# Attention's steady loop: the weighted-values unit placed directly behind the score units, the row unit behind it

## The chip, the cores and the metric

The kernel runs on one core of a Trainium2 chip. A core has five engines that matter here: TensorE (PE, matmuls; PEld is its weight load, which overlaps the matmuls), VectorE (DVE), ScalarE (ACT), GpSimd (POOL) and SyncE (SP, which issues DMAs). Each takes its own instructions in order and waits for the others on semaphores. The metric is device time of one execution in microseconds (us), lower is better. Matmul operands come from SBUF, results go to PSUM.

## What is computed

The program is two post-norm layers: attention and a mixture of experts, then a linear attention block and a second mixture. The change lies in the first attention alone, which is (2 sequences of 1024 tokens, width 128, 16 heads of 8):

```
q, k, v = x @ Wq, x @ Wk, x @ Wv
latent_kv = (k + v) @ W_down_kv
k_rec, v_rec = latent_kv @ W_up_k, latent_kv @ W_up_v
scores = clip(einsum('bhqd,bhkd->bhqk', qh, kh) * scale)
scores = clip(scores * decay[|i - j|])
attn = softmax(scores, axis=-1)
out = einsum('bhqk,bhkd->bhqd', attn, vh)
x = layernorm(x + out @ Wo)
```

## The kernel before

Attention handles 32 heads (2 sequences by 16), four to a group. A head is walked in 8 steps, one per tile of 128 keys; step = 8m + t is tile t of head m, and 256 steps make up the loop over `LAST` at the end of TensorE's program. In one step TensorE issues:

- two score units S (`score_unit`, L567 for the matmul): the scores of tile t against 1024 queries, in two halves of 512, into three rotating PSUM tiles `score`. At t = 0 a late unit (`score_late`, L578) makes the 32 by 32 diagonal blocks of all 8 tiles. `free_score` waits until ScalarE has read the tile used three units earlier.
- a row unit R (`row_unit`, L461): the same products, without the shift, for a tile `LEAD` = 15 steps further on, into one of two PSUM tiles `row`. VectorE reduces each to a maximum (L964, `junk`, `top`); `free_row` waits until VectorE is through with the row before last. The last of the 256 row units is issued in step 240.
- a weigh unit W (`weigh`, L596): the exponentials `prob` of a tile, `WEIGH_LAG` = 5 steps back, times the values, summed over a head's tiles in `out_ps`. `weighs_at` says which: one tile per step, except in a group's first head (m = 4, 8, ..., 28, called a leader here), where step t = 5 has none and t = 6 has two, as `out_ps` must be copied out between groups.
- at t = 2 a small transpose `turn_neg` (L500) of the next head's maxima, and once per group, at t = 7, the transposes `turn_out` (L535), which go to a row buffer and wait for one like a row unit.

ScalarE takes the exponential of each score half (L724). GpSimd adds the late diagonal blocks into `prob` (L873): four additions after tile 3 and four after tile 7 of each head. W waits for these (`added`): tile 0 of a head is weighed at t = 5 and needs the additions after tile 3; tile 4 is weighed at t = 1 of the next head and needs those after tile 7. At t = 1 GpSimd also splits the row maxima of the next head (L800 to L806), which `turn_neg` turns. VectorE's `reach` (L997) runs once the last of these is done.

TensorE's order within a step is written out by hand in the lines that the diff touches: S, S, (late), R, W, then `turn_neg` or `turn_out`. The same lists `slots_at` and `weighs_at` number the semaphore values on the other engines; no number depends on the order of R against W.

Of the kernel before, what the change touches and what calls it, by code (L numbers as in the profile page):

```python
# [131 lines left out]
def attention(nc, mem, dram, io):  # L132
# [3 lines left out]
    with ExitStack() as ctx:  # L136
# [99 lines left out]
        def unit(m, tile, part):  # L236

            return score_at["tile", m, 2 * tile + part]
# [9 lines left out]
        def leads_group(m):  # L248

            return m > 0 and m % GH == 0  # L250

        def weighs_at(step):

            m, t = divmod(step - WEIGH_LAG, SB)
            if leads_group(m):
                tiles = {0: (), 1: (0, 1)}.get(t, (t,))
            else:
                tiles = (t,)
            return [(m, tile) for tile in tiles] if 0 <= m < NH else []
# [4 lines left out]
        def slots_at(step):  # L264

            n = step + LEAD
            if n < NR:
                yield "row", n  # L270
            if step >= GH * SB and step % (GH * SB) == OUT_AT:
                yield "out", step // (GH * SB) - 1
            if step == STEPS - LEAD + VERDICT_AT:
                yield "verdict", 0
# [137 lines left out]
        def _(pe):  # L412
# [83 lines left out]
            def turn_neg(m):  # L496

                out = free_score(neg_unit(m))
                pe.wait_ge(neg_chain, NEG_STEPS * (m + 1))
                pe.transpose(out[0:NPART * SB, 0:P // 2].bitcast(BF16),  # L500
                             neg_parts[:, m % 2, :, :], ident_b[:, :]).then_inc(score_ready, 1)
# [17 lines left out]
            def row_unit(n):  # L519

                m, t = n // SB, n % SB
                tile, h = of_head(m)
                rows_loaded(n)
                out = free_row(slot_at["row", n])
                for half in range(2):
                    last = by_columns(out[:, half * HALF:(half + 1) * HALF], tile[0:KR, 0, 0, h, t * P:(t + 1) * P],
                                      tile[0:KR, 0, 1, h, half * HALF:(half + 1) * HALF])
                last.then_inc(row_ready, 1)

            def turn_out(g):  # L530

                out = free_row(slot_at["out", g])
                pe.wait_ge(o_copied, g + 1)
                for n in range(4):
                    last = pe.transpose(out[:, n * P:(n + 1) * P], o_t[:, n * P:(n + 1) * P], ident[:, :])  # L535
                last.then_inc(row_ready, 1)

            def add_extents():

                out = free_row(slot_at["verdict", 0])  # L540
                pe.wait_ge(ones_in, 1)
                pe.wait_ge(squared, 4)
                pe.wait_ge(reached, 4)
                pe.matmul(out[0:1, 0:8], ones[:, :], extent[:, :], start=True, stop=True).then_inc(row_ready, 1)

            def score_unit(m, t, part):

                tile, h = of_head(m)
                at, begin, end = t * P, part * HALF, (part + 1) * HALF
                if t == 0 and part == 0:  # L550
                    pe.wait_ge(stacks_in[1][m // 2 % 4], (m // 8 + 1) * LOADS * 16)
                    if m < 2 * GH and m % 2 == 0:
                        pe.wait_ge(masks_in[m // 2], 64)
                    pe.wait_ge(neg_in[m % 2], (m // 2 + 1) * 32)
                out = free_score(unit(m, t, part))
                below, above = (lambda c: (1, begin, at + c, KX)), (lambda c: (0, at + c + SUB, end, KX))
                if end <= at:
                    pieces = [lambda c: (1, begin, end, KX)]
                elif begin > at:
                    pieces = [lambda c: (0, begin, end, KX)]  # L560
                else:
                    pieces = [below, lambda c: (0, at + c, at + c + SUB, KM), above]
                for piece in pieces:
                    for c in range(0, P, SUB):
                        half, a, b, rows = piece(c)
                        if a < b:
                            last = pe.matmul(out[c:c + SUB, a - begin:b - begin], tile[0:rows, half, 1, h, at + c:at + c + SUB],  # L567
                                             tile[0:rows, half, 0, h, a:b], start=True, stop=True)
                last.then_inc(score_ready, 1)

            def score_late(m):

                tile, h = of_head(m)
                out = free_score(late_unit(m))
                for t in range(SB):
                    for c in range(0, P, SUB):
                        at = t * P + c
                        last = pe.matmul(out[c:c + SUB, t * SUB:(t + 1) * SUB], tile[0:KM, 1, 1, h, at:at + SUB],  # L578
                                         tile[0:KM, 1, 0, h, at:at + SUB], start=True, stop=True)
                last.then_inc(score_ready, 1)  # L580

            def weigh(m, t):

                g, h = m // GH, m % GH
                if t == 0 and h == 0:
                    pe.wait_ge(v_staged, 2 * (g + 1))
                    if g:  # L590
                        pe.wait_ge(o_copied, g)
                pe.wait_ge(added, 2 * GH * m + GH * (t // 4 + 1 + (m == NH - 1 and t >= 6)))
                pe.wait_ge(score_read, unit(m, t, 1) + 1)
                moving = prob[:, t, :].rearrange("p (w c q) -> p w c q", w=2, q=P)
                for c in range(4):
                    last = pe.matmul(out_ps[32 * c:32 * c + 32, h // 2 * (S // 4):(h // 2 + 1) * (S // 4)],  # L596
                                     v_aug[g % 3][:, t, h, :], moving[:, :, c, :],
                                     start=(t == 0 and h == 0), stop=(t == SB - 1 and h == GH - 1), skip_group_check=True)
                last.then_inc(weighted, 1)

            pe.wait_ge(values_set, 3)
            for step in range(LAST):
                m, t = step // SB, step % SB
                if step < STEPS:
                    for part in range(2):
                        score_unit(m, t, part)
                    if t == 0:
                        score_late(m)
                slots = list(slots_at(step))
                if slots and slots[0][0] == "row":  # L610
                    row_unit(slots.pop(0)[1])
                for head, n in weighs_at(step):
                    weigh(head, n)
                if t == NEG_AT and m + 1 < NH:
                    turn_neg(m + 1)
                for kind, n in slots:
                    if kind == "out":
                        turn_out(n)
                    else:
                        add_extents()  # L620
# [1869 lines left out]
```

## Time and profile before

| | |
|---|---|
| median of three runs | 883.4 us (882.27 to 884.43) |
| the profiled execution | 878.61 us, of which the span from first to last instruction is 877.1 us |
| TensorE busy | 731.4 us, 83% of the span |
| VectorE busy | 585.2 us, 67% |
| ScalarE busy | 479.3 us, 55% |
| GpSimd busy | 301.0 us, 34% |
| granted TensorE clock, mean | 0.908 of 2.4 GHz |

A timeline row has the start in us, the duration in us, engine, line, operation, what is written and read, and how many instructions were merged into the row; in square brackets stand the idle time of the engine just before and what ended it. A matmul's recorded duration includes the time until its result is out and overlaps that of the next, so the pace of TensorE is read from the distance of starts, not from durations. Attention's steady loop lies between about 54 and 416 us.

### The profile page before, as it was taken

How to read it: one execution, taken by the hardware profiler on the slowest of the kernel's cores; microseconds unless marked ns; L12 is line 12 of the kernel's file. 1: busy time of each engine (PE TensorE's matmuls, PEld its weight loads, DVE VectorE, ACT ScalarE, POOL GpSimd, SP SyncE). 2: the span in 40 equal slices, each digit the busy share in tenths (PEclk: the TensorE clock that was granted, in tenths of full speed). 3: DMA queues.
4: the chain of work that ended last, by engine and by line, in shares of the span. 5: the costliest groups of instructions: out<-in, count | busy, mean ns of one | idle time of the engine just before them, and what ended most of it. 6: DMA issues, size and time to landing. Idle time of an engine off the chain costs nothing. (4 is left out here: it accounts for less than half of the span.)

```text
span 877.1 us, 28517 instructions
## 1 busy us (share of the span) xinstructions
PE 731.4 (83%) x11905; PEld 474.0 (54%) x11905; DVE 585.2 (67%) x1341; ACT 479.3 (55%) x1011; POOL 301.0 (34%) x597
## 2 busy tenths in 40 slices
PE   6989999999999999997529849999995993129990
PEld 3546566666666566654418736666663562016770
DVE  2788889898989889982643234767677445753434
ACT  4748978787888888886224544445442332012222
POOL 2566644343434343434016613412120000025542
PEclk9999999999999999999758959999998996558995
DMA  6544453322212221000671128000000004001104
GB/s 193 165 113 114 107 139 96 96 59 59 59 58 59 58 58 32 4 5 3 206 223 47 41 87 288 1 2 1 2 2 1 0 1 145 3 13 42 41 25 149
DMA packets 41616, 61.37 MB, mean 70 GB/s; under 512 B 11364, under 2 KB 22317, under 8 KB 41488
## 3 DMA queue, kind: packets, MB, share of 16 engines
q1 hardware_dynamic: 37274, 51.01, 20.2%
q0 software_dynamic: 2304, 4.74, 1.9%
q10 hardware_dynamic: 1910, 3.80, 1.4%
q8 instruction: 95, 1.56, 0.7%
q14 instruction: 33, 0.27, 0.1%
HBM read 44.19 MB, written 15.07 MB: 68 GB/s over the span
## 5 line engine op out<-in xcount | busy, mean ns | idle before, releaser
L964 DVE CUSTOM_DVE_ANT_0 junk<-row,rest 128x1024 bf16<-128x1024 f32 x256 | 311.8, 1224 | 40.8 <-PE row L461 22.5
L724 ACT ACTIVATE prob<-score 128x512 f32<-128x512 f32 x512 | 276.2, 598 | 66.9 <-PE score L567 65.5
L873 POOL TENSOR_TENSOR prob<-prob,prob_late 32x128 f32<-32x128 f32 (+1 forms) x260 | 118.3, 455 | 175.7 <-ACT prob L724 161.0
L567 PE MATMUL score<-stack 75*32 75x512 bf16 (+13 forms) x3968 | 168.0, 277 | 2.6 <-DMA stack<-neg_rows 1.7
L596 PE MATMUL out_ps<-prob,v_aug 128*32 128x256 f32 x2048 | 157.1, 381 | 5.4 <-POOL prob L873 5.1
L461 PE MATMUL row<-stack 72*32 72x512 bf16 x1928 | 149.3, 379 | 0.9 <-issue 0.9
L567 PEld LDWEIGHTS score<-stack 75*32 75x32 bf16 (+1 forms) x3968 | 105.4, 96 | 67.0 <-ACT prob L724 7.8
L596 PEld LDWEIGHTS out_ps<-prob,v_aug 128*32 128x32 f32 x2048 | 63.8, 110 | 53.8 <-POOL prob L873 13.2
L2115 PE MATMUL outs<-vm_w,mixed 128*64 128x256 f32 x512 | 61.8, 382 | 1.1 <-ACT mixed L2233 1.1
L1544 PE MATMUL up_ps<-rows_t,up_w 128*128 128x320 f32 (+1 forms) x192 | 60.3, 441 | 1.3 <-DVE rows_t L1775 1.2
L2092 POOL TENSOR_TENSOR sums<-sums,gathered 128x128 f32<-128x128 f32 x62 | 28.2, 455 | 90.2 <-ACT gathered L2207 84.0
L461 PEld LDWEIGHTS row<-stack 72*32 72x32 bf16 x1928 | 52.2, 95 | 12.4 <-issue 1.8
L1865 POOL DMA_INDIRECT rows_in<-rows,owner x36 | 35.1, 974 | 64.9 <-DVE owner L1772 54.6
L1877 POOL DMA_INDIRECT results<-rows_out,owner x36 | 35.8, 993 | 39.1 <-DVE rows_out L1789 32.9
L2115 PEld LDWEIGHTS outs<-vm_w,mixed 128*64 128x64 f32 x512 | 38.3, 137 | 18.7 <-issue 6.2
L2226 ACT ACTIVATE squares<-outs 128x256 f32<-128x256 f32 x60 | 18.2, 390 | 54.0 <-PE outs L2115 54.0
L1616 ACT ACTIVATE acted<-up_ps 128x320 f32<-128x320 f32 x32 | 14.0, 437 | 57.7 <-PE up_ps L1544 57.7
L1544 PEld LDWEIGHTS up_ps<-rows_t,up_w 128*128 128x128 f32 x192 | 35.0, 203 | 11.2 <-issue 4.4
L2263 DVE TENSOR_REDUCE o_mean<-squares 128x4 f32<-128x512 f32 x32 | 20.5, 681 | 28.5 <-ACT squares L2226 27.5
L2115 PE MATMUL work<-h_t,a_w 128*64 128x128 f32 x512 | 33.2, 284 | 2.8 <-ACT gathered L2207 2.8
L2115 PEld LDWEIGHTS work<-h_t,a_w 128*64 128x64 f32 x512 | 29.6, 142 | 9.4 <-ACT mixed L2233 9.2
L1852 POOL MEMSET ones<- 128x128 bf16 x2 | 0.4, 204 | 92.4 <-POOLq L2294 73.2
(320 smaller groups left out, 1029.8 us busy)
## 6 DMA issues: line engine op xcount, KB each, us to landing
stack<-parts_dram SPq DMA_DIRECT2D x32, 288.0 KB
stack<-parts_dram SPq DMA_DIRECT2D x96, 96.0 KB
parts_dram<-prob SPq DMA_DIRECT2D x12, 256.0 KB
parts_dram<-spare SPq DMA_DIRECT2D x12, 256.0 KB
results<-x_tok SPq DMA_DIRECT2D x12, 256.0 KB, 3.7
up_w<-in_L_ffn_w_dram SPq DMA_DIRECT2D x1, 2048.0 KB, 9.4
rows<-x_tok SPq DMA_DIRECT2D x8, 256.0 KB, 3.9
y<-results SPq DMA_DIRECT2D x8, 256.0 KB, 4.3
```

The costliest lines, as they stand in the source:

```text
L461: last = pe.matmul(out[c:c + 32, :], keys[:, c:c + 32], queries, start=True, stop=True)
L567: last = pe.matmul(out[c:c + SUB, a - begin:b - begin], tile[0:rows, half, 1, h, at + c:at + c + SUB], tile[0:rows, half, 0, h, a:b], star ...
L596: last = pe.matmul(out_ps[32 * c:32 * c + 32, h // 2 * (S // 4):(h // 2 + 1) * (S // 4)], v_aug[g % 3][:, t, h, :], moving[:, :, c, :], st ...
L724: act.activation(prob[:, t, w * HALF:(w + 1) * HALF], score[n % NS][:, :], ACT.Exp).then_inc(score_read, 1)
L873: pool.tensor_tensor(own, own, late, ALU.add).then_inc(added, 1)
L964: dve.tensor_tensor_reduce(junk[:, slot % 2, :], row[slot % 2][:, :], rest[:, S - P - t * P:2 * S - P - t * P], 1.0, LOWEST, ALU.mult, ALU ...
L1544: last = pe.matmul(up_ps[n % 2][j][:, 0:cap], w_up[:, j, e, c * P:(c + 1) * P], rows_t[:, e * cap:(e + 1) * cap], start=True, stop=True)
L1865: pool.indirect_dma_start(rows_in[:, t, :], None, rows[:, :], bass.IndirectOffsetOnAxis(owner[:, 1, t:t + 1], 0)).then_inc(r_in[t], 16)
L1877: pool.indirect_dma_start(results[:, :], bass.IndirectOffsetOnAxis(owner[:, 0, t:t + 1], 0), rows_out[:, t, :], None, bounds_check=K * T - ...
L2092: pool.tensor_tensor(sums[:, n % 2, j, :], before, gathered[:, j, :], ALU.add).then_inc(summed, 1)
L2115: last = pe.matmul(out[c:c + HC], stationary[:, c:c + HC], moving, start=start, stop=stop)
L2263: last = dve.tensor_reduce(mean[:, n % 2, of], squares[:, of, :], AX, ALU.add)
```

## The change

In each step the loop over `weighs_at` is moved ahead of the row unit. Nothing is added or removed; all other engines keep their programs.

```
                 slots = list(slots_at(step))
+                for head, n in weighs_at(step):
+                    weigh(head, n)
                 if slots and slots[0][0] == "row":
                     row_unit(slots.pop(0)[1])
-                for head, n in weighs_at(step):
-                    weigh(head, n)
                 if t == NEG_AT and m + 1 < NH:
                     turn_neg(m + 1)
```

## Rows read from the trace of the kernel before

**Rows 1.** Busy time by stretch; columns named in the first line, PEclk is granted clock.
```profile
core 0: us, PE busy (x) PEld busy (x) DVE busy (x) ACT busy (x) POOL busy (x), PEclk, DMA share, GB/s
60.00:70.00 10.00, 9.50 (x246) 6.00 (x246) 8.74 (x16) 7.85 (x17) 7.43 (x14) 1.00 0.37 95
...
160.00:210.00 50.00, 49.89 (x1275) 30.43 (x1271) 45.07 (x76) 41.72 (x83) 19.76 (x54) 1.00 0.25 68
...
400.00:405.00 5.00, 4.37 (x106) 2.67 (x110) 0.00 (x0) 2.78 (x6) 1.62 (x5) 0.71 0.02 3
405.00:410.00 5.00, 5.00 (x118) 2.97 (x110) 0.00 (x0) 4.57 (x11) 1.81 (x5) 0.94 0.01 3
```

**Rows 2.** Waits from 60 to 450 us: who waited for whom, total us, times, longest.
```profile
PEld out_ps L596 <- POOL prob L873: 13.2, 27, 3.3
```

**Rows 3.** Timeline, all engines: tile 7 of head 17 to t = 2 of head 18.
```profile
255.00 0.63 PE L567 MATMUL score<-stack 75*32 75x512 bf16 x15
...
256.67 2.02 POOL L873 TENSOR_TENSOR prob<-prob,prob_late 32x128 f32<-32x128 f32 x4 [3.73 <-ACT prob L724]
...
257.90 0.64 PE L567 MATMUL score<-stack 75*32 75x128 bf16 x16
...
258.36 0.62 PE L461 MATMUL row<-stack 72*32 72x512 bf16 x8
...
258.79 0.62 PE L596 MATMUL out_ps<-prob,v_aug 128*32 128x256 f32 x8
```

**Rows 4.** The same timeline: additions after tile 3 of head 17, units of t = 5.
```profile
250.91 2.02 POOL L873 TENSOR_TENSOR prob<-prob,prob_late 32x128 f32<-32x128 f32 x4 [1.78 <-ACT prob L724]
...
252.81 0.61 PE L461 MATMUL row<-stack 72*32 72x512 bf16 x8
...
253.24 0.62 PE L596 MATMUL out_ps<-prob,v_aug 128*32 128x256 f32 x8
```

**Rows 5.** Timeline, end of the loop: a weigh unit that waits, no row unit left.
```profile
391.05 2.03 POOL L873 TENSOR_TENSOR prob<-prob,prob_late 32x128 f32<-32x128 f32 x4 [3.73 <-ACT prob L724]
...
393.14 0.64 PE L596 MATMUL out_ps<-prob,v_aug 128*32 128x256 f32 x8 [0.21 <-POOL prob L873]
...
393.59 0.64 PE L567 MATMUL score<-stack 75*32 75x256 bf16 x16
```

**Rows 6.** Timeline, end of the loop: weigh units directly behind score units.
```profile
395.92 0.62 PE L567 MATMUL score<-stack 75*32 75x512 bf16 x15
...
396.36 0.61 PE L596 MATMUL out_ps<-prob,v_aug 128*32 128x256 f32 x8
```

**Rows 7.** Timeline of head 0: the additions after tile 3 and their weigh unit.
```profile
59.19 2.03 POOL L873 TENSOR_TENSOR prob<-prob,prob_late 32x128 f32<-32x128 f32 x4 [0.18 <-ACT prob L724]
...
61.33 0.64 PE L596 MATMUL out_ps<-prob,v_aug 128*32 128x256 f32 x8 [0.33 <-issue]
```

**Rows 8.** Timeline of a leader, head 8: additions, t = 6, and the turn at t = 7.
```profile
149.34 2.03 POOL L873 TENSOR_TENSOR prob<-prob,prob_late 32x128 f32<-32x128 f32 x4 [1.78 <-ACT prob L724]
...
152.41 0.60 PE L461 MATMUL row<-stack 72*32 72x512 bf16 x8
...
152.84 1.04 PE L596 MATMUL out_ps<-prob,v_aug 128*32 128x256 f32 x16
...
153.07 1.22 DVE L964 CUSTOM_DVE_ANT_0 junk<-row,rest 128x1024 bf16<-128x1024 f32 x1
...
155.13 0.66 PE L535 MATMUL row<-ident,o_t 128*128 128x128 f32 x4
```

**Rows 9.** Timeline, head 18: last split of the row maxima and its transpose.
```profile
259.87 0.20 POOL L806 TENSOR_TENSOR neg_parts<-top_left,neg_parts 128x8 bf16<-128x8 f32 x1
...
260.54 0.22 PE L500 MATMUL score<-ident_b,neg_parts 128*24 128x128 bf16 x1
```

**Rows 10.** Timeline, end of the loop: VectorE's reach beside GpSimd's additions for head 30.
```profile
394.59 1.22 DVE L997 CUSTOM_DVE_ANT_0 junk<-y 128x1024 bf16<-128x1024 f32 x1 [1.28 <-POOL neg_parts L806]
...
396.05 4.53 POOL L873 TENSOR_TENSOR prob<-prob,prob_late 32x128 f32<-32x128 f32 x4 [1.59 <-ACT prob L724]
```

More of the change, by code:

```diff
@@ L609, in _ @@
                 slots = list(slots_at(step))
+                for head, n in weighs_at(step):
+                    weigh(head, n)
                 if slots and slots[0][0] == "row":
                     row_unit(slots.pop(0)[1])
-                for head, n in weighs_at(step):
-                    weigh(head, n)
                 if t == NEG_AT and m + 1 < NH:
```

## The prediction, made before the changed kernel was run

> **What bounds the kernel now.** I read the table of stretches first: in the steady loop TensorE is busy 49.89 of 50 us at a granted clock of 1.00, VectorE 45.07, ScalarE 41.72, GpSimd 19.76 [rows 1]. So TensorE sets the pace of this stage, and an idle moment of TensorE lengthens it by as much. The pace shows in the distance of starts: row unit R at 252.81, weigh unit W at 253.24, 0.43 us for a unit [rows 4]. What matters is then the slack of every wait of TensorE. The list of waits has W waiting for GpSimd's additions, 13.2 us in 27 cases, in the row of weight loads [rows 2]: these are loads that came late ahead of a matmul that was mostly still on time. I therefore went through the timeline and compared, for each group of additions, its end with the start of the W that needs it, and with the start of the R that stands ahead of that W, which is the place that W takes over.
>
> **The change, part by part.** No instruction is added or removed, and no DMA moves; on TensorE 8 matmuls of R and those of W change places in steps 5 to 240. Only waits can change.
>
> *Additions after tile 7, needed by W at t = 1.* They end at 256.67 + 2.02 = 258.69; W starts at 258.79, straight behind R of 258.36 [rows 3]; the other heads repeat it. So R's 0.43 us is just what covers the additions. The chain that leads to them starts with the score unit of tile 7 at 255.00 and goes through ScalarE to GpSimd, 3.69 us, and does not depend on R or W; TensorE's work between that score unit and W's place is one R less after the change. W would be reached at 258.36. A W that really waits starts 0.06 us behind the additions (391.05 + 2.03 = 393.08, W at 393.14), and 0.45 us pass until the next unit (393.59) in place of 0.43 [rows 5]. The new wait is 258.69 + 0.06 - 258.36 = 0.39, with the 0.02 a loss of 0.41 us. Behind the waiting W on TensorE's queue now stand R (so VectorE and, behind it, the row maxima) and the next step's S (so ScalarE): all are late by it, and TensorE, having no slack, does not catch up. It concerns heads 0 to 28 (the last R is in step 240) without the seven leaders, 22 times: 22 x 0.41 = 9.0 us.
>
> *Additions after tile 3, needed by W at t = 5.* End 250.91 + 2.02 = 252.93, R at 252.81, W at 253.24 [rows 4]. W has 0.31 us to spare and gives up 0.43: 252.93 + 0.06 - 252.81 = 0.18 us, with the 0.02 0.20. Heads 0 to 29 without the leaders, 23 times: 4.6 us. In the first heads GpSimd has other work and is later: in head 0 the additions end at 61.22 and W starts at 61.33, 0.11 behind [rows 7], which makes the loss up to 0.40 there. For the heads 0 to 7 together I add 0.5 us, between 0 and 7 x 0.20 = 1.4.
>
> *Leaders* (4, 8, ..., 28) lose neither. Their first W stands at t = 6: additions end at 149.34 + 2.03 = 151.37, W at 152.84 [rows 8], 1.47 to spare against 0.43; and the turn of a group's output adds about 0.6 us of TensorE work before t = 1. But R of t = 6 goes behind two weigh units, from 152.41 to about 152.41 + 2 x 0.43 = 153.27. VectorE begins 0.66 later (153.07 - 152.41) and takes 1.22 [rows 8], so that row buffer is free at 155.15 + 0.06 = 155.21, and the turn, at 155.13 now [rows 8], waits some 0.1 us: 7 x 0.1 = 0.7 us.
>
> *The row maxima* end up to 0.43 later as R of t = 0 moves. The split ends at 259.87 + 0.20 = 260.07, its transpose stands at 260.54 [rows 9]: 260.07 + 0.43 + 0.06 = 260.56, a tie, but the transpose itself moves back by the 0.41 of the wait at t = 1. I count nothing; without that cover it costs 0.02 a head.
>
> *Pairs of neighbours.* Does S, W, R issue as fast as S, R, W? W directly behind S is to be seen where no R is left: 395.92 to 396.36, 0.44 us [rows 6], against R behind S, 257.90 to 258.36, 0.46 [rows 3]. R directly behind W does not occur; the nearest is S behind W, 0.45 [rows 5], and W behind R, 0.43 [rows 4]. I take no difference, with bounds of 0.01 us for 236 steps either way: 2.4 us.
>
> *The end of the loop.* The additions for head 30 take 4.53 us where others take 2.02, while VectorE runs its four reach passes from 394.59 on [rows 10, 3]. These start behind the last row's maxima, so relative to the additions they come 0.43 later and can hold the last addition that much longer: 0.3 us, between 0 and 0.43. The Trainium skill (SBUF — State Buffer, SBUF: two separate sides) says that a VectorE operation with two SBUF inputs and a GpSimd operation that reads SBUF hold one pair of ports against each other for a whole instruction. By that rule the last addition would end with the last reach pass, so the sum's 0.3 would be 0.43; the trace's 4.53 against 2.02 agrees with it.
>
> **Sum:** 9.0 + 4.6 + 0.5 + 0.7 + 0.3 = 15.1 us. The profiled execution took 878.6 us (span 877.1 and 1.5 around it) and would take 893.7. It lies 4.8 below the median of the runs, 883.4; on that the forecast is 898.5.
>
> Bounds of what the trace of before doesn't show: the waits at t = 5 may vanish if the additions start earlier behind units that come late (-4.6), the neighbours give 2.4 either way, and a wait may cost up to 0.15 us more if what stands behind it can't be prepared meanwhile (45 x 0.15 = +6.8; rows 5 show 0.02). Ends: 883.4 + 15.1 - 7.0 = 891.5, and 883.4 + 15.1 + 2.4 + 4.6 = 905.5 (two thirds of the 6.8, as the row nearest to it shows almost none).
>
> **Rivals.**
> *Row buffers set the pace* (same). If R waited in truth for VectorE to free a buffer in each step, the new waits would fall into slack that exists. For it: a step is 1.32 us, three units of 0.44, and a VectorE pass of 1.22 with its readout nearly fills it. Against it: VectorE is idle 5 of 50 us, and TensorE 0.1 [rows 1]. Then the time stays at 883.4 within a few tenths. 4%.
> *W fills TensorE's wait ahead of R* (faster). One mechanism: wherever TensorE stands idle before R for a row buffer or a late load, W, whose data are five steps old, could run in that hole. All TensorE idles is what could be won: 0.11 us per 50, some 0.7 over the loop, and 0.5 in the stretch from 60 to 70 [rows 1], so about 1.2 us: 882.2. The sign turns only if the additions end more than 0.39 earlier than the rows say. 3%.
> *The clock falls* (much slower). TensorE gets 45 holes. After a stretch with long waits the granted clock was 0.71, then 0.94 [rows 1], between the levels of 1.2 and 2.4 GHz. At 0.94 for the loop's 330 us the price is 330 x 0.06 = 20 us on top: 918. Against it: with 0.5 us idle in 10 the clock was 1.00 from 60 to 70 [rows 1], and the new holes are of that share. The Trainium skill (TensorE: Matmul & The Clock Gate, A second HAM failure mode: psum-queue depth-cycling) says that short idle times between groups of matmuls in each iteration can make the clock swing; by it this rival would be the likely one, and the stretch from 60 to 70 speaks against it here. 4%.
> *Only the wait at t = 1 appears* (slower, less): 883.4 + 10.5 = 893.9, inside the range. 10%.
>
> **How the numbers follow.** Forecast with its bounds 79%, only t = 1 10%, pace by row buffers 4%, holes filled 3%, clock 4%. The likeliest gives 898.5; 891.5 to 905.5 leaves out the last three and about a tenth of the first. A measurement of this kernel tells 0.2%, 1.8 us, from no change: faster 0.03, same 0.04, slower 0.93.
>
> **What would show it.** Right: in steady heads W of t = 1 and t = 5 starts 0.05 to 0.1 behind the end of the additions with TensorE idle 0.4 and 0.2 ahead of it; a head (eight steps of 1.32 us and the late unit, some 10.9) takes 0.6 us longer; TensorE's busy share in the loop falls from 49.89 of 50 to about 47.3; leaders are unchanged but for 0.1. Wrong: additions ending well before W's new place; idle TensorE ahead of R or S in place of W; a granted clock below 1.00 between 160 and 360 us.

## The result, and the profile after

The changed kernel took 893.25 us (median of 4 runs, 892.65 to 901.29) against 882.84 for the kernel before (4 runs, 877.79 to 884.43): ratio 1.0125, interval 1.0076 to 1.0174. Run again beside more runs of the kernel before, it was 894.92 against 881.15, ratio 1.0177, interval 1.0135 to 1.0219 (the experiment moved_again). The profiled execution took 892.65 us, span 891.1, where that of before took 878.61 and 877.1: 14.0 us more.

The waits of the changed kernel from 60 to 450 us, in the same columns as [rows 2]:

```profile
ACT prob L724 <- PE score L567: 74.2, 184, 4.0
DVE junk L964 <- PE row L461: 39.7, 110, 1.0
...
PEld out_ps L596 <- POOL prob L873: 23.9, 47, 3.6
```

The first two of these rows in the kernel before:

```profile
ACT prob L724 <- PE score L567: 58.5, 183, 3.1
DVE junk L964 <- PE row L461: 20.4, 64, 1.4
```

The weight loads of W now wait 23.9 us for GpSimd in 47 cases; before it was 13.2 in 27 [rows 2]. ScalarE and VectorE, which take what TensorE makes, wait for it longer as well: this is how a stall of the engine that sets the pace looks from outside.

The timeline of the changed kernel, from t = 5 of head 18 to t = 1 and 2 of head 19 (answers to [rows 3, 4, 9]):

```profile
269.91 0.62 PE L567 MATMUL score<-stack 75*32 75x512 bf16 x16
...
270.55 0.16 PEld L596 LDWEIGHTS out_ps<-prob,v_aug 128*32 128x32 f32 x8 [0.22 <-POOL prob L873]
270.56 0.64 PE L596 MATMUL out_ps<-prob,v_aug 128*32 128x256 f32 x8
271.01 0.62 PE L461 MATMUL row<-stack 72*32 72x512 bf16 x8
...
274.43 2.02 POOL L873 TENSOR_TENSOR prob<-prob,prob_late 32x128 f32<-32x128 f32 x4 [3.93 <-ACT prob L724]
...
275.70 0.66 PE L567 MATMUL score<-stack 75*32 75x128 bf16 x16
...
276.50 0.16 PEld L596 LDWEIGHTS out_ps<-prob,v_aug 128*32 128x32 f32 x8 [0.53 <-POOL prob L873]
276.50 0.64 PE L596 MATMUL out_ps<-prob,v_aug 128*32 128x256 f32 x8
...
276.96 0.62 PE L461 MATMUL row<-stack 72*32 72x512 bf16 x8
...
278.12 0.20 POOL L806 TENSOR_TENSOR neg_parts<-top_left,neg_parts 128x8 bf16<-128x8 f32 x1
...
278.71 0.22 PE L500 MATMUL score<-ident_b,neg_parts 128*24 128x128 bf16 x1
```

At t = 1 the additions end at 274.43 + 2.02 = 276.45 and W starts at 276.50, 0.05 behind; from the score unit before it 0.80 us have passed (275.70 to 276.50), where S, W in a step without a wait takes 0.45. At t = 5 it is 0.65 (269.91 to 270.56). The row unit follows 0.46 and 0.45 behind W. The transpose of the row maxima stands 0.4 behind its data (278.32 to 278.71): it waits for nothing, as the wait at t = 1 has pushed it back too. (Behind a leader there is no wait at t = 1, and there the transpose does wait; see the experiments by step.)

A leader, head 8, of the changed kernel (answers to [rows 8]):

```profile
150.96 2.03 POOL L873 TENSOR_TENSOR prob<-prob,prob_late 32x128 f32<-32x128 f32 x4 [1.70 <-ACT prob L724]
...
153.97 1.07 PE L596 MATMUL out_ps<-prob,v_aug 128*32 128x256 f32 x16
...
156.15 0.65 PE L461 MATMUL row<-stack 72*32 72x512 bf16 x8
156.80 0.42 PEld L535 LDWEIGHTS row<-ident,o_t 128*128 128x128 f32 x4 [0.50 <-DVE top L964]
```

No wait for additions (152.99 against 153.97), and the turn now waits for VectorE: it stands 0.65 behind the unit ahead of it.

Busy time in one stretch of the changed kernel, in the columns of [rows 1]:

```profile
160.00:210.00 50.00, 49.44 (x1224) 30.89 (x1220) 43.17 (x73) 39.91 (x80) 18.97 (x55) 1.00 0.23 62
```

The clock stays at 1.00. TensorE's busy time has fallen only from 49.89 to 49.44, but its matmuls in 50 us from 1275 to 1224.

For the loop as a whole I use TensorE's timeline. From the first score unit to the last row unit the kernel before takes 337.3 us (54.09 to 391.42) and the changed one 352.6 (51.74 to 404.37): 15.3 more. From there to the last weigh unit it is 24.0 (to 415.46) and 25.3 (to 429.71): 1.3 more. What lies ahead of the loop was 2.35 us shorter in this execution (the first score unit at 51.74 in place of 54.09), where the change touches nothing.

### The profile page after: what moved, and what is told of

Same layout as the page of the kernel before. It is cut to its first block and busy times, and to the rows that moved or that the text cites. A ratio compares the mean times of both kernels' runs of the same rounds, so it can differ in the third digit from the quotient of the medians.

```text
span 891.1 us, 28517 instructions
## 1 busy us (share of the span) xinstructions
PE 739.8 (83%) x11905; PEld 482.7 (54%) x11905; DVE 585.1 (66%) x1341; ACT 478.7 (54%) x1011; POOL 301.9 (34%) x597
## 5 line engine op out<-in xcount | busy, mean ns | idle before, releaser
L567 PE MATMUL score<-stack 75*32 75x512 bf16 (+15 forms) x3968 | 171.2, 277 | 2.2 <-DMA stack<-neg_rows 1.9
L596 PE MATMUL out_ps<-prob,v_aug 128*32 128x256 f32 x2048 | 162.6, 386 | 10.7 <-POOL prob L873 6.6
L461 PE MATMUL row<-stack 72*32 72x512 bf16 x1928 | 152.5, 379 | 0.0
L567 PEld LDWEIGHTS score<-stack 75*32 75x32 bf16 (+1 forms) x3968 | 108.5, 96 | 65.7 <-ACT prob L724 7.1
L461 PEld LDWEIGHTS row<-stack 72*32 72x32 bf16 x1928 | 60.9, 96 | 39.2
L596 PEld LDWEIGHTS out_ps<-prob,v_aug 128*32 128x32 f32 x2048 | 59.2, 109 | 31.6 <-POOL prob L873 23.9
L1544 PEld LDWEIGHTS up_ps<-rows_t,up_w 128*128 128x128 f32 x192 | 34.8, 202 | 11.2 <-issue 4.4
```

What stands on the lines that cost most here:

```text
L461: last = pe.matmul(out[c:c + 32, :], keys[:, c:c + 32], queries, start=True, stop=True)
L1544: last = pe.matmul(up_ps[n % 2][j][:, 0:cap], w_up[:, j, e, c * P:(c + 1) * P], rows_t[:, e * cap:(e + 1) * cap], start=True, stop=True)
```

## Experiments

Theory: the change costs what TensorE waits at W for GpSimd's additions, and nothing else of weight. Rivals: the order S, W, R costs in each step, by the pace of units or by late rows; or one of the two waits is not there.

**moved_again**: the changed kernel without an edit.

> The changed kernel once more, beside the kernel before on one chip, as the profiles say +15.3 us for the loop up to the last row unit and the two medians only +10.4. Theory (the 45 waits are in every execution; the smaller difference of medians is the spread of the start of the program): +13 to +17 us, ratio 1.015 to 1.019. Rival (something that the one profile doesn't show gives 5 us back): +9 to +11, ratio near 1.0125.

Measured: 894.92 us (892.17 to 901.02) against 881.15, ratio 1.0177 [1.0135, 1.0219], which is 15.6 us of 881.15; the two medians lie 13.8 apart. Its profile has 351.9 us up to the last row unit, 14.6 more than before, where the first had 15.3. The 15 us are there in both profiles; the first medians were of four runs that scatter by several us.

**lag6_moved**: every weigh unit one step later.

```
-WEIGH_LAG = 5
+WEIGH_LAG = 6
```

> The moved order, with WEIGH_LAG 6 in place of 5: every weigh unit comes one step (1.32 us of TensorE work) later, so the additions it needs are done some 0.9 us before it. Theory (weigh units wait for GpSimd's additions): all 45 waits go, the loop up to the last row unit takes what it took before the change (339.0 us from the first score unit to W of step 241, against 353.9 with the change); time 0 to +2 us from the kernel before. Rival (the order S, W, R itself costs, or the late row unit starves VectorE): the loop stays near 354, time +10 to +14 us.

Measured: 882.06 us, ratio to the kernel before 1.0031 [0.9998, 1.0064]; 338.5 us up to the last row unit (54.33 to 392.84). Its waits of W, from 60 to 450 us:

```profile
PEld out_ps L596 <- POOL prob L873: 3.9, 3, 2.6
```

From 47 cases to 3, and of the 15.3 us up to the last row unit 14 are gone, with the moved order kept. The theory stands. What is left there, 1.2 us, is taken up below. The time of this kernel is no measure of the order alone, as the larger lag also shortens the end of the loop (22.4 us in place of 24.0); the control for it is lag6_before, further down.

**moved_but_t1_t5, moved_t1_only, moved_t5_only**: the order chosen by step. Against the kernel before, the first of them has this edit; the others have `ahead = t == 1` and `ahead = t == 5`.

```
                 slots = list(slots_at(step))
+                ahead = t not in (1, 5)
+                if ahead:
+                    for head, n in weighs_at(step):
+                        weigh(head, n)
                 if slots and slots[0][0] == "row":
                     row_unit(slots.pop(0)[1])
-                for head, n in weighs_at(step):
-                    weigh(head, n)
+                if not ahead:
+                    for head, n in weighs_at(step):
+                        weigh(head, n)
```

> W ahead of R in the steps t = 0, 2, 3, 4, 6, 7 of a head; in t = 1 and t = 5, where the additions are needed, R first as before. Theory (only the two waits cost): loop 339 to 340 us, time -0.5 to +1 us from the kernel before, though three quarters of the moves are made. Rival (each moved step costs, about 14 us over 236 steps): three quarters of it, +10 us.

> W ahead of R only in the steps t = 1, which need the additions after tile 7. Theory: 22 waits of 0.41 us, +9.0 us in the loop up to W of step 241, and the end of the loop as with the change (0 to +2); time +9 to +11. Rival (cost per moved step): one eighth of 14, +2 us.

> W ahead of R only in the steps t = 5, which need the additions after tile 3. Theory: 23 waits of 0.20 us and somewhat more in the first heads, +4.6 to +5.1 us in the loop; time about +5. Rival (cost per moved step): +2 us; rival (these waits vanish): 0.

Measured: 883.77 us, ratio 1.0015 [0.9984, 1.0046], without the two steps; 891.8, ratio 1.0118 [1.0069, 1.0166], with t = 1 alone; 882.88, ratio 1.0032 [0.9996, 1.0068], with t = 5 alone, whose +0.3% cannot be told from none by the times (1.4 us between the medians, where about 5 had been expected). In the profiles it can: its loop up to the last row unit takes 342.0 us (54.47 to 396.46), 4.7 more than before and as expected. For all of these kernels the pace can be compared further back in the loop. It repeats from group to group, so I read it from the last split of row maxima in head 17 to that in head 21, four heads with one leader among them. On GpSimd's timeline these are, for the kernel before:

```profile
248.94 0.20 POOL L806 TENSOR_TENSOR neg_parts<-top_left,neg_parts 128x8 bf16<-128x8 f32 x1
...
293.64 0.20 POOL L806 TENSOR_TENSOR neg_parts<-top_left,neg_parts 128x8 bf16<-128x8 f32 x1
```

for the changed kernel:

```profile
255.28 0.20 POOL L806 TENSOR_TENSOR neg_parts<-top_left,neg_parts 128x8 bf16<-128x8 f32 x1
...
302.05 0.20 POOL L806 TENSOR_TENSOR neg_parts<-top_left,neg_parts 128x8 bf16<-128x8 f32 x1
```

for moved_t1_only (the same line, five further down):

```profile
258.03 0.20 POOL L811 TENSOR_TENSOR neg_parts<-top_left,neg_parts 128x8 bf16<-128x8 f32 x1
...
304.00 0.20 POOL L811 TENSOR_TENSOR neg_parts<-top_left,neg_parts 128x8 bf16<-128x8 f32 x1
```

for moved_t5_only:

```profile
251.92 0.20 POOL L811 TENSOR_TENSOR neg_parts<-top_left,neg_parts 128x8 bf16<-128x8 f32 x1
...
297.24 0.20 POOL L811 TENSOR_TENSOR neg_parts<-top_left,neg_parts 128x8 bf16<-128x8 f32 x1
```

for moved_but_t1_t5:

```profile
255.75 0.20 POOL L811 TENSOR_TENSOR neg_parts<-top_left,neg_parts 128x8 bf16<-128x8 f32 x1
...
300.87 0.20 POOL L811 TENSOR_TENSOR neg_parts<-top_left,neg_parts 128x8 bf16<-128x8 f32 x1
```

and for lag6_moved:

```profile
249.09 0.20 POOL L806 TENSOR_TENSOR neg_parts<-top_left,neg_parts 128x8 bf16<-128x8 f32 x1
...
294.15 0.20 POOL L806 TENSOR_TENSOR neg_parts<-top_left,neg_parts 128x8 bf16<-128x8 f32 x1
```

| | four heads, us | over before | for each of three heads that are not leaders |
|---|---|---|---|
| before | 44.70 | | |
| changed | 46.77 | 2.07 | |
| t = 1 alone | 45.97 | 1.27 | 0.42 |
| t = 5 alone | 45.32 | 0.62 | 0.21 |
| all but these two | 45.12 | 0.42 | |
| all, lag 6 | 45.06 | 0.36 | |

The two steps alone make 1.27 + 0.62 = 1.89 of the 2.07. The six other moved steps cost 0.42 for four heads, 0.1 a head, where I had expected at most 1 us over the whole loop (0.1 for 30 heads is 3); the whole loop of moved_but_t1_t5 can't be used for that, as its early heads ran at a low clock (below). The lag 6 kernel shows in which units the 0.36 lies. From the timeline of lag6_moved:

```profile
270.90 0.65 PE L461 MATMUL row<-stack 72*32 72x512 bf16 x8
271.13 0.20 POOL L806 TENSOR_TENSOR neg_parts<-top_left,neg_parts 128x8 bf16<-128x8 f32 x1
...
271.45 0.09 PEld L500 LDWEIGHTS score<-ident_b,neg_parts 128*24 128x24 bf16 x1 [0.40 <-ACT prob L724]
271.48 0.22 PE L500 MATMUL score<-ident_b,neg_parts 128*24 128x128 bf16 x1
...
271.95 0.63 PE L596 MATMUL out_ps<-prob,v_aug 128*32 128x256 f32 x8
...
276.77 0.65 PE L567 MATMUL score<-stack 75*32 75x512 bf16 x15
...
277.22 0.63 PE L596 MATMUL out_ps<-prob,v_aug 128*32 128x256 f32 x8
...
277.66 0.62 PE L461 MATMUL row<-stack 72*32 72x512 bf16 x8
...
278.09 0.64 PE L567 MATMUL score<-stack 75*32 75x32 bf16 x15
...
278.54 0.44 PE L578 MATMUL score<-stack 107*32 107x32 bf16 x32
...
278.86 0.64 PE L596 MATMUL out_ps<-prob,v_aug 128*32 128x256 f32 x8
```

and from that of the kernel before:

```profile
249.18 0.62 PE L596 MATMUL out_ps<-prob,v_aug 128*32 128x256 f32 x8
...
249.61 0.22 PE L500 MATMUL score<-ident_b,neg_parts 128*24 128x128 bf16 x1
...
250.17 0.61 PE L461 MATMUL row<-stack 72*32 72x512 bf16 x8
...
256.76 0.44 PE L578 MATMUL score<-stack 107*32 107x32 bf16 x32
...
257.03 0.63 PE L461 MATMUL row<-stack 72*32 72x512 bf16 x8
```

S, W, R, S follow at 0.45, 0.44, 0.43, a step of 1.32 as before: neighbours cost nothing in a plain step. But W behind the late unit comes after 0.32 us (278.54 to 278.86), where R came after 0.27 (256.76 to 257.03 in the kernel before), and from R by way of the transpose to the next W it takes 1.05 (270.90 to 271.95), where the kernel before needs 0.99 from W to R (249.18 to 250.17).

The second of these goes with a wait, not with the pace of neighbours: the transpose stands 0.58 behind the unit ahead of it, where it was 0.43. It needs the last split of the row maxima, which ends at 271.13 + 0.20 = 271.33, as R of t = 0 now comes later; its weight load follows at 271.45. The profile names ScalarE as the releaser, but the score tile that the transpose takes was last read in step t = 1, before 270.57. From 60 to 450 us lag6_moved and moved_but_t1_t5 have 29 such waits each, and the kernel before none. The changed kernel has 8, seven of them in the head behind a leader, where no wait at t = 1 holds the transpose back too: at 161.79, 0.57 behind R of 161.22, with its split ending at 161.65.

**reach_after_adds**: the order of before; VectorE's reach passes, two at a time, behind the additions for head 30.

```
                         for b in range(B):
+                            dve.wait_ge(added, 2 * GH * (NH - 2) + GH * (b + 1))
                             for side in range(2):
                                 reach(b, side)
```

> The order of before; VectorE's four reach passes wait for GpSimd, two behind the additions after tile 3 of head 30, two behind those after tile 7. Theory (the passes slow the additions beside them): the additions take 2.02 us in place of 4.53, TensorE's longest wait in the loop 0.7 in place of 3.15, the end of the loop (last row unit to last weigh unit) 21.5 us in place of 24.0; time -2 to -3 us. Rival (the additions are slow there for another reason, or the next wait takes over): end of the loop stays within 0.5 of 24.0, time unchanged.

Measured: 875.33 us, ratio to the kernel before 0.9951 [0.9916, 0.9986]; 21.3 us from the last row unit to the last weigh unit. Its timeline:

```profile
396.92 2.02 POOL L873 TENSOR_TENSOR prob<-prob,prob_late 32x128 f32<-32x128 f32 x4 [1.58 <-ACT prob L724]
...
398.99 0.64 PE L596 MATMUL out_ps<-prob,v_aug 128*32 128x256 f32 x8 [0.64 <-POOL prob L873]
...
404.14 1.23 DVE L997 CUSTOM_DVE_ANT_0 junk<-spare 128x1024 bf16<-128x1024 bf16 x1 [2.66 <-POOL prob L873]
```

The additions take 2.02 in place of 4.53 [rows 10], and the later passes 1.23 in place of 1.47 (396.89 in the kernel before): each held the other. The ratio is worth 4.3 us, more than the 2 to 3 expected and than the 2.8 at the end of the loop; where the rest lies was not found.

**moved_reach**: the changed kernel with the same edit.

> The changed kernel, with the four reach passes behind the additions as in reach_after_adds. It tells where the change's extra at the end of the loop comes from (25.3 us from the last row unit to the last weigh unit against 24.0 before). Theory (the reach passes, which begin later, hold the additions longer, and TensorE's clock falls after the longer wait): without them the end of the loop is 21.3 to 21.6 us, as in reach_after_adds, the granted clock there stays at 1.00, and the time is 4 us below the changed kernel, 890 or +9 to +12 from the kernel before. Rival (the order itself costs at the end): 22.5 us or more.

Measured: 891.27 us, ratio 1.0136 [1.0102, 1.0170]; 21.1 us from the last row unit (409.56) to the last weigh unit (430.70). So the 1.3 us that the change adds at the end need the reach passes. The times do not show the 4 us below the changed kernel that I had expected: 1.0136 lies between that kernel's two ratios, 1.0125 and 1.0177. The clock goes with the size of the 1.3. For the changed kernel, in the columns of [rows 1]:

```profile
409.00:414.00 5.00, 1.57 (x35) 0.68 (x32) 3.74 (x6) 2.18 (x5) 4.33 (x4) 0.88 0.01 2
414.00:419.00 5.00, 5.00 (x100) 2.73 (x93) 0.00 (x0) 2.51 (x5) 0.83 (x2) 0.50 0.01 3
```

and for moved_reach:

```profile
409.00:414.00 5.00, 4.42 (x129) 2.46 (x116) 2.08 (x4) 4.37 (x10) 2.29 (x8) 1.00 0.01 3
414.00:419.00 5.00, 4.22 (x109) 2.25 (x105) 2.38 (x4) 4.26 (x9) 1.81 (x4) 1.00 0.03 6
```

After a wait of 3.43 us the granted clock is 0.50, 1.2 GHz, for five us; in the kernel before, whose wait is 3.15, the five us behind it have 0.66 (401 to 406 us). With the passes out of the way it is 1.00 throughout. Up to the W that waits nothing is lost: it stands 9.24 us behind the last row unit (404.37 to 413.61), before 9.21 (391.42 to 400.63). The 1.3 us all lie behind it, where this W already takes 0.86 to the next unit (413.61 to 414.47) and the one before took 0.46 (400.63 to 401.09). The other profiles go the same way: with a wait of 3.43 or 3.44 (moved_again, moved_but_t1_t5) the end of the loop takes 25.2 and 25.5 us, with 3.15 and 3.17 (moved_t1_only, moved_t5_only) 24.1. That the clock makes all of the 1.3 is argued from this and not shown: in moved_again the five us from that W on (413.2 to 418.2) have 0.66 too, with one more wait of 0.63 behind them.

**lag6_before, lag6_before_reach**: the order of before with WEIGH_LAG 6, without and with the edit of reach_after_adds.

> The order of before with WEIGH_LAG 6, the control for the larger lag. Theory: W has 1.3 us more of slack and nothing waited for it in the steady loop, so the steady heads stay at 44.7 us for four; 0.5 to 1 us less in the first heads, whose additions are late; time 0 to -2 us. Rival (the lag itself saves or costs at the end of the loop): more than 2 us either way.

> The order of before, WEIGH_LAG 6 and the reach passes behind the additions. Theory: both savings, which lie in different places, add up: -2 to -5 us from the kernel before. Rival: with the later weigh units the end of the loop is bound by the last additions, and the larger lag gives nothing: as reach_after_adds alone.

Measured: 875.65 us, ratio 0.9954 [0.992, 0.9987]; and 871.96 us (871.17 to 879.33), ratio 0.9905 [0.9871, 0.9938]. The steady heads of lag6_before are unchanged (253.49 to 298.19, 44.70 us for four), as expected. That it saves about 4 us where I had given 0 to 2 is a miss, and the rival that I had named: 1.7 us of it lie at the end of the loop (22.4 us in place of 24.0), which I had not counted; the rest may lie in the first heads, which this profile can't price, as it has the low clock there. Against this control the moved order with lag 6 is not free: 1.0031 / 0.9954 = 1.008, some 7 us, from two sets of runs, give or take 4. The profiles hold 0.36 us for four heads of it, 2.9 for 32, and an end of the same length (22.4); the rest is not placed. The two savings together beat both kernels, by 1% against the one before: about 8 us, where 2 to 5 had been expected; as expected they add up (0.49% and 0.46%).

## Why the prediction was right, and where a step was off

The forecast was 15.1 us, made up to 893.7 for the profiled execution and 898.5 on the median; the profiled execution took 892.65, the medians 893.25 and 894.92. That 892.65 lies so near to 893.7 is in part luck: up to its last weigh unit the loop grew by 16.6 us (361.4 to 378.0), 1.5 more than the forecast, and the start of the program happened to be 2.35 shorter.

- **Additions after tile 7**, 0.41 a head: measured 0.42 by t = 1 alone. **Additions after tile 3**, 0.20: measured 0.21. W starts 0.05 behind the additions, as [rows 5] said. Both waits were read off the slack of the old order, row by row, and that was enough.
- **Leaders**: the turn 0.1 later, measured 0.65 - 0.54 = 0.11 (156.15 to 156.80 above; in the trace of before 154.59 to the 155.13 of [rows 8]). The transpose in the head behind each leader waits as well, see the row maxima.
- **Row maxima**: no wait where the wait at t = 1 covers them, as expected. Taking that cover for given everywhere was a slip: the seven heads behind leaders have none, and there the transpose waits. Without cover a head loses 0.06 between the unit ahead of the transpose and the one behind it (lag6_moved), where the prediction had 0.02.
- **Sum up to the last row unit**: 9.0 + 4.6 + 0.5 + 0.7 = 14.8; measured 15.3 and, in the second profile, 14.6 (351.90 - 337.33). Behind this agreement two errors offset each other. From the first score unit to the late unit of head 8 the sum has 6 x 0.41 + 7 x 0.20 + 0.1 + 0.5 = 4.5, the profiles 3.6 and 2.9 (90.13 us before; 93.72 and 93.02 after), so the 0.5 for the first heads is not borne out. From there to the late unit of head 30 the sum has the other 10.3, the profiles 11.2 each.
- **Pairs of neighbours**, taken as no difference with 2.4 us either way: right for S, W, R, off by 0.05 for W behind the late unit. With the wait of the transpose that makes about the 0.09 a head of lag6_moved (0.36 for four). In the changed kernel little of it is seen, 2.07 - 1.89 = 0.18 for four heads, of which 0.11 is the leader's turn. In three heads of four both lie beside a W that waits at t = 1 anyway; the one head behind a leader would add its 0.09, 0.20 in all. This was not tried by itself.
- **The end of the loop**, 0.3: measured 1.3. The term was mis-sized. The additions themselves went from 4.53 to 4.68, 0.15 more, within the term; but up to the W that waits for them this costs 0.03. What I left out is what follows a longer wait there, a lower granted clock, though [rows 1] showed 0.71 at that place; that it makes up all of the 1.3 stays open. The rule of the Trainium skill that I had put beside it (SBUF — State Buffer, SBUF: two separate sides) agrees with reach_after_adds: 4.53 and 1.47 us side by side, 2.02 and 1.23 apart. The 0.43 that I had worked out by it does not: 0.15 was measured.
- **From the sum to the time**: adding it to the median of before put the forecast 4 to 5 us too high against the medians. That median, of three runs, was high: the sets that followed have 881.5, 881.2 and 877.9.
- **What would show it**: the busy share of TensorE was to fall to about 47.3 of 50; it fell to 49.44. This step failed. A matmul's record of 0.6 us outlasts its 0.43 us of issue, so most of a hole of 0.2 to 0.4 us is covered by the record before it: from 269.91 + 0.62 to 270.56 only 0.03 us look idle. The count of matmuls and the idle time of the weight loads show it. The Trainium skill says that matmul busy time is a bad measure of how close a kernel is to roofline, because matmuls are pipelined (Trainium Kernel Development and Optimization, Performance Expectations). This trace agrees: 0.9% less busy time with 4% fewer matmuls.
- **Rivals**: row buffers do not set the pace (moved_t1_only would have been free). Nothing was won in TensorE's holes. The wait at t = 1 is not the only one (moved_t5_only). The granted clock is 1.00 in the steady loop in spite of some 45 new holes. The rule of the Trainium skill that the prediction put beside the rival of the falling clock (TensorE: Matmul & The Clock Gate, A second HAM failure mode: psum-queue depth-cycling) gave it a reason to swing; it does not swing in these profiles. At the end of the loop, behind one hole of 3.4 us, it fell to 0.50.

## What to carry to other kernels

In a hand-ordered stream on the engine that sets the pace, a unit that waits for other engines needs independent work ahead of it that lasts as long as their chain; compare the end of the awaited work with the start of the unit ahead of the waiter, and a swap is priced, here to a hundredth of a microsecond for each of the two waits. If another order is wanted, buy the slack first with a larger lag: with one step more, the same order cost 0.3% against the kernel before, and some 0.8% against the old order with the same lag, where it had cost 1.2 to 1.8%. And read the holes of TensorE from the distance of starts, not from its busy share.

## What the runs showed that I had not expected

The runs of one kernel scatter by ten microseconds (876.0 to 887.8 for the kernel before in one set), and the profiles show a place for part of it: the first heads. The kernel before and lag6_before, in the columns of [rows 1]:

```profile
60.00:65.00 5.00, 4.67 (x132) 3.06 (x132) 4.63 (x9) 3.70 (x9) 4.77 (x6) 1.00 0.50 116
```

```profile
60.00:65.00 5.00, 5.00 (x75) 3.33 (x69) 3.33 (x6) 2.85 (x6) 3.23 (x3) 0.50 0.21 65
65.00:70.00 5.00, 5.00 (x99) 2.97 (x92) 2.46 (x4) 2.00 (x5) 1.99 (x5) 0.50 0.21 62
```

In five of the eleven profiles TensorE runs at 1.2 GHz for 10 to 20 us, from about 2 us after the first score unit on; in the others the granted clock is 1.00 there from the start. In lag6_before two heads then take 29.2 us (55.31 to 84.51, by the last split of row maxima) in place of the 21.7 of the kernel before (57.58 to 79.27). It falls on kernels of either order (moved_but_t1_t5, moved_t1_only, lag6_before, lag6_before_reach and moved_reach had it, the kernel before and the changed one had not), so a difference of some us needs many runs, or a stretch of the profile behind that place. TensorE is idle just before the first score unit, 1.66 us in the kernel before and 2.13 in lag6_before; whether filling that time would settle it was not tried.
